# Order of work around the attention of a ViT layer: the queue of the shifted copies, a weight split behind a LayerNorm, the place of a normalisation, and idle products on TensorE

## The chip, the cores and the metric

The kernel runs on one core of one Trainium2 chip. The metric is the device time of one execution in microseconds. Engines are called by the profile's names: PE is TensorE (PEld its weight loads), DVE is VectorE, ACT is ScalarE, POOL is GpSimd, SP is SyncE, which here only starts DMAs.

## What is computed

Eight images of 128x128 pixels and three channels become 512 tokens of 192 features, and one transformer layer follows. Cut to what matters:

```python
tokens = concat(x, four one-pixel shifts of x) in 16x16 patches     # 512 tokens, 3840 values each
h  = layernorm(tokens) * gamma + beta, times w (3840x192), + b
n  = layernorm(h)                                                   # "LayerNorm one"
q, k, v = split(n @ qkv_w.T + qkv_b), 12 heads of 16
attn = q k.T * 16**-0.5, allowed where j % 8 == 0 and j <= i, or j == i, or j == i - 1
h  = h + softmax(attn) v @ out_w.T + out_b
f  = layernorm(h)                                                   # "LayerNorm two"
for e in range(8):                                                  # mixture of experts, two largest of eight
    h += weight_e * (gelu(f @ w1[e] + b1[e]) @ w2[e] + b2[e])       # 192 -> 768 -> 192
```

All values are float32. The key of the token just before (j == i - 1) matters for what follows: its value rows are the value rows moved down by one token.

## The kernel before

Each engine has one hand-written queue of instructions, and semaphores join the queues. An engine that waits holds up all that stands behind the wait in its queue. The 512 tokens are four tiles of 128 (`t` = 0 to 3), taken in two groups of two (`g` = 0, 1). Products that need more than one float32r pass are split into a high part (copied by ACT) and a low part (source less high part, by DVE or POOL).

The stages, in order: patch embedding (until about 37 us), its statistics and LayerNorm one per group, transposed q and k, values, sparse scores, softmax, the sum over values, the output projection, LayerNorm two, the router, then eight experts, in loops that SP, POOL, ACT, PE and DVE each walk in step. Nearly all of the time behind 95 us is the experts' products on PE.

What stands around the change:

- **SP** (L389 to L441). Behind the loads of experts 0 and 1 it waits for `s_sps` to reach 2, that is for both groups' scores to be complete on PE (`near_scores(1)`, L1007), and loads the biases of layer two, `b2_rows` (L423, L424). They lie in the memory of q, the key blocks and `near_t`, hence the wait. Behind that stand the **shifted values**: for each tile `t` it waits for `s_vtok` (ACT has copied the tile's values out of PSUM, `values(g)`, L693) and starts two DMAs from SBUF to SBUF that move 127 rows down by one token (L426 to L429). Then the loads of experts 2 to 7.
- **POOL** (L444 to L587). After its constants, `split_low_w1(pool, 0, 0)` (L538, operations at L315 and L320) makes the low parts of expert 0's first weights; then come the reciprocal roots: `st4[:, 5]` of the patches (L550), `rstd(0, g)` of LayerNorm one (L542); then `split_low_w2` (L555, operation at L329). `near_values(g)` (L557) waits for the exponentials and for the shifted copies of its group, multiplies and adds: two products at L562, one sum at L567.
- **DVE** (L1209 on). `patch_statistics(g)` (L1345: L1349, two at L1212, L1354), `less_mean`, `embedding`, `statistics`, `normalised(0, g)` (L1386), `low_parts`. For group 1, `key_blocks(0)` (L1399, it needs k of group 0 from PE) stands ahead of `normalised(0, 1)`. `outputs(g)` (L1466) waits for `near_values(g)`; then `residual(g)` with LayerNorm two's statistics.
- **ACT** (L590 on). `mask_x` (L677) is copied behind the high parts of expert 0's weights (`split_high`, L670 to L675). Of group 1, `high_parts(1, ...)` of the normalised tokens stands behind `values(0)`. Behind the attention, `last_columns_again` and `high_parts(g, s_at, ...)` (L739) serve the projection; a load of the Gelu table (L740) and three splits of expert 1 follow.
- **PE** (L770 on). `masks(0)`, `masks(1)` open the score banks (L980), then `transposes(0, n1, ...)` (L930, operation at L940), the product of the value bias (L1066), q and k of group 0, `values(0)`, `values(1)`, and only then the transposes of group 1. `keep_busy(3)` (L1016) issues three products whose result nobody reads; it stands three times around the projection.

Of the kernel before, what the change touches and what calls it, by code (L numbers as in the profile page):

```python
# [12 lines left out]
P = 128  # L13
PATCH = 16
LN_EPS = 1e-5
HEADS = 12
# [4 lines left out]
def vit_tower(nc, x, tok_gamma, tok_beta, tok_w, tok_b, qkv_w, qkv_b, out_w, out_b,  # L21
# [33 lines left out]
    with ExitStack() as ctx:  # L55
# [256 lines left out]
        def split_low_w1(pool, e, slot):  # L312
            st, ws = staged[slot], wsplit[slot]
            pool.wait_ge(s_w1hi, e * 2 + 1)
            nc.gpsimd.tensor_tensor(ws[:, W1L:W1L + F], st[:, 0:F], ws[:, W1H:W1H + F].bitcast(F32),  # L315
                                    ALU.subtract).then_inc(s_w1m, 1)

            pool.wait_ge(s_w1m, e + 1)
            pool.wait_ge(s_w1hi, e * 2 + 2)
            nc.gpsimd.tensor_tensor(ws[REM:P, W1R:W1R + F], st[REM:P, F:2 * F],  # L320
                                    ws[REM:P, W1R:W1R + F].bitcast(F32), ALU.subtract).then_inc(s_w1lo, 1)
            pool.wait_ge(s_w1lo, e + 1)
# [9 lines left out]
        def copy(o, a):  # L332
            return nc.scalar.activation(o, a, ACT.Copy)  # L333
# [55 lines left out]
        @block.sync  # L389
        def _(sp):  # L390
            wv = tok_w.rearrange("(p k) e -> p (k e)", k=SHIFTS * C)

            for c in range(C):
                sp.dma_start(early[:, c * QR * IMG:(c + 1) * QR * IMG],
                             x[:, c].rearrange("b (r q) w -> r b (q w)", q=QR)).then_inc(d_img[c], 16)
            sp.wait_ge(c_edge, 4)
            for half in range(2):
                for s in range(SHIFTS):
                    lo = half * P + OFF[s]
                    first, last = max(0, lo), min(2 * P, lo + P)  # L400
                    for a, z in pieces(first, last):
                        sp.dma_start(wsh[a - lo:z - lo, s, half],
                                     wv[a:z, s * C * D:(s + 1) * C * D]).then_inc(d_wsh[half][s], 16)


            sp.wait_ge(c_halo0, 1)
            pv = tok_w.rearrange("(k y x s c) e -> y x s c k e", k=2, x=PATCH, s=SHIFTS, c=C)

            last_row = ((PATCH - 1) * PATCH * SHIFTS + 1) * C
            for c in range(C):  # L410
                sp.dma_start(w_halo[QR * c:QR * (c + 1)], pv[:, 0, 1, c]).then_inc(d_halo_w, 16)
                sp.dma_start(w_halo[QR * (C + c):QR * (C + c + 1)], pv[:, PATCH - 1, 2, c]).then_inc(d_halo_w, 16)
                above_below = bass.AP(tensor=tok_w.tensor, offset=(3 * C + c) * D,
                                      ap=[[SHIFTS * C * D, PATCH], [last_row * D, 2], [1, D]])
                sp.dma_start(w_halo[64 + PATCH * c:64 + PATCH * (c + 1)], above_below).then_inc(d_halo_w, 16)
            sp.dma_start(tokb_row[:], tok_b.unsqueeze(0)).then_inc(d_tokb, 16)
            small_dmas(sp)

            sp.wait_ge(s_xt, XGROUPS)
            load_expert(sp, 0, 0)  # L420
            sp.wait_ge(s_ht, 4)
            load_expert(sp, 1, 1)
            sp.wait_ge(s_sps, G)  # L423
            sp.dma_start(b2_rows, b2.rearrange("e d -> (e d)").unsqueeze(0).broadcast_to([P, E * D])).then_inc(d_b2, 16)  # L424
            sp.wait_ge(s_first_cols, 2)
            for t in range(TT):  # L426
                sp.wait_ge(s_vtok, t + 1)
                for a, z in pieces(1, P):
                    sp.dma_start(vv[a:z, t, 1], vv[a - 1:z - 1, t, 0]).then_inc(d_prev[t], 16)  # L429

            with sp.Fori(1, E // 2) as i:
                for slot in range(2):

                    sp.wait_ge(s_w1lo, i * 2 + slot - 1)
                    sp.wait_ge(s_w2lo, i * 2 + slot - 1)
                    load_expert(sp, i * 2 + slot, slot)
            for t in range(TT):
                sp.wait_ge(s_acc, E * TT + t + 1)
                sp.dma_start(out[t * 2:t * 2 + 2].rearrange("b s d -> (b s) d"),
                             acc[:, t]).then_inc(d_out, 16)  # L440
            sp.wait_ge(d_out, 16 * TT)  # L441
# [3 lines left out]
        def _(pool):  # L445
# [89 lines left out]
            pool.wait_ge(s_beta, 1)  # L535
            nc.gpsimd.memset(vv[0:1, :, 1], 0.0).then_inc(s_first_cols, 1)
            nc.gpsimd.memset(qk_prod[:, :, 1, :, 0:1], 0.0).then_inc(s_first_cols, 1)
            split_low_w1(pool, 0, 0)  # L538

            def rstd(which, g):  # L540
                pool.wait_ge(s_ve, which * G + g + 1)
# [9 lines left out]
                if g == 0:  # L551
                    rstd(0, 0)
            rstd(0, 1)
            pool.wait_ge(s_nlo, 1)
            split_low_w2(pool, 0, 0)  # L555

            def near_values(g):  # L557
# [33 lines left out]
        def _(act):  # L591
# [35 lines left out]
            def small_high(n):  # L627
                rem, _, _, col = WGROUPS[n]
                act.wait_ge(s_watps, n + 1)
                width = 384 if col == 0 else SPAN - 384  # L630
                copy(wat[:, 2 if rem else 0, col:col + width], ps[:, WB[n], 0:width]).then_inc(s_wathi, 1)
# [13 lines left out]
            for c in range(C):  # L645
# [20 lines left out]
            nc.scalar.activation(st4[:, 1], ps[:, BETAB, 400:400 + 2 * TT:2], ACT.Copy,  # L666
                                 scale=1.0 / FEAT).then_inc(s_meansq, 1)
            small_high(2)
            act.wait_ge(d_stage[0], 16 * STAGE_DMAS)
            split_high(0, 0)  # L670
            split_high(0, 1)
# [1 line left out]
            copy(b1t[:], ps[:, WB[3], 400:400 + E * FC]).then_inc(s_wathi, 1)  # L673
            split_high(0, 2)
            split_high(0, 3)  # L675
            act.wait_ge(s_mask, 2)
            copy(mask_x[:], mask[:, :].unsqueeze(1).unsqueeze(1).broadcast_to([P, 2, HEADS, NS])).then_inc(s_maskx, 1)  # L677

            def high_parts(g, ps_ready, banks, dst, done):
                act.wait_ge(ps_ready, g + 1)  # L680
# [38 lines left out]
            act.wait_ge(d_bqk, 16 * BQK_DMAS)  # L719
            transposed_q(0)  # L720
            last_columns_again(0, 1, n1)
            values(0)
            high_parts(1, s_nt, NTB, nt, s_nhi)
            near_rows(0)
            transposed_q(1)
            exponentials(0)
# [44 lines left out]
        def _(pe):  # L771
# [241 lines left out]
                                          start=False, stop=(t == 1))  # L1013
                mm.then_inc(s_sps, 1)

            def keep_busy(count):  # L1016

                for _ in range(count):
                    nc.tensor.matmul(ps[:, N2B[1], :], wat[:, 0, 0:P], wat[:, 0, 0:512], start=True, stop=True)

            def transposed_p(g):

# [32 lines left out]
            pe.wait_ge(s_meansq, 1)  # L1055
            pe.wait_ge(s_watlo, 2)
            pe.wait_ge(s_bias, 1)
            masks(0)
            masks(1)
            transposes(0, n1, s_n, lambda t: t + 1, NTB, s_nt, s_ndup)  # L1060

            pe.wait_ge(s_watlo, 4)
# [9 lines left out]
            pe.wait_ge(s_nlo, 1)  # L1072
            transposed_q(0)
            transposed_k(0)
            values(0)
            values(1)
            pe.wait_ge(s_row, 1)
            transposes(1, n1, s_n, lambda t: t + 1, NTB, s_nt, s_ndup)
            strided_scores(0)
            near_by_heads(0)  # L1080

# [14 lines left out]
            strided_values(0)  # L1096
            repeated_v(2)
            repeated_v(3)
            constant_rows(0)
            transposed_p(1)  # L1100
            transposes(0, ao, s_ao, lambda t: t // 2 + 1, ATB, s_at, s_aodup)
            strided_values(1)
            constant_rows(1)
            projection(0)
            pe.wait_ge(s_vbd, TT)
            keep_busy(3)
            transposes(1, ao, s_ao, lambda t: t // 2 + 1, ATB, s_at, s_aodup)
            keep_busy(3)
            projection(1)
# [100 lines left out]
        def _(dve):  # L1210
# [213 lines left out]
            dve.wait_ge(d_rows, 16)  # L1424
            dve.wait_ge(s_vbias, 1)
            tt(const_row[:], ps[:, VBB, 0:D], outb_row[:], ALU.add).then_inc(s_row, 1)
            key_blocks(0)
            normalised(0, 1, h, n1)

            def near_products(g):  # L1430

# [200 lines left out]
```

## Time and profile before

| | us |
|---|---|
| median of 3 runs | 208.27 (207.12 to 212.69) |
| the profiled execution | 207.39 |
| its span, first to last instruction | 205.7 |
| PE busy in the span | 177.0 (86%) |
| DVE, ACT, POOL busy | 142.8, 115.5, 78.7 |
| mean granted clock of TensorE | 0.950 |

The profiled execution's own time is 1.7 us more than its span: that part lies around the instructions. Shares of busy time are means over stages with different limits, so the order of the work in the stage between 36 and 90 us has to be read from the chain of waits and the timelines.

### The profile page before, as it was taken

To read this page: it belongs to the slowest core of one execution; us is meant where nothing else is said; L and a number is where in the kernel's file an instruction comes from. 1 tells how busy PE (TensorE), PEld (TensorE's weight loads), DVE (VectorE), ACT (ScalarE), POOL (GpSimd) and SP (SyncE) were. 2 spreads that over 40 slices of the span, in tenths; PEclk is the share of its full clock that TensorE was granted. 3 is DMA by queue.
4 is the path that set the end of the run, shared out by engine and by line. 5 is a ranking of instruction groups with operands and counts; after the bars stand their busy time and mean duration, and the time that the engine had idled before them with its cause. 6 is when DMAs were issued, how large, how long until landed. Compare 5 with 4: busy or idle time off the path is not lost.

```text
span 205.7 us, 3447 instructions
## 1 busy us (share of the span) xinstructions
PE 177.0 (86%) x1131; PEld 152.3 (74%) x1131; DVE 142.8 (69%) x319; ACT 115.5 (56%) x206; POOL 78.7 (38%) x102
## 2 busy tenths in 40 slices
PE   0597799549889079689999999999999999999994
PEld 0584659439567038477798998999989999999894
DVE  4499973896582083546967886986878859868853
ACT  2498445521323220829567759679677596795540
POOL 7874001825000551129306624535366245363000
PEclk9999999957999655999999999999999999999999
DMA  6999998000004490000530062080450620000002
GB/s 127 227 325 286 244 249 176 8 0 2 0 3 121 122 237 18 0 3 0 153 116 3 0 184 83 13 253 4 121 146 0 193 75 2 0 3 0 0 0 77
DMA packets 14691, 18.38 MB, mean 89 GB/s; under 512 B 2435, under 2 KB 10744, under 8 KB 14678
## 3 DMA queue, kind: packets, MB, share of 16 engines
q1 hardware_dynamic: 14134, 18.19, 33.7%
q10 hardware_dynamic: 544, 0.03, 0.2%
q8 instruction: 6, 0.10, 0.2%
q14 instruction: 7, 0.06, 0.1%
HBM read 17.44 MB, written 0.39 MB: 87 GB/s over the span
## 4 chain that ended last, share of the span: by engine, by line
PE 71%; DVE 13%; ACT 5%; DMA 4%; issue 3%; POOL 2%; SPq 2%; DVEq 0%; POOLq 0%
PE ps L371 31%; PE ps L1137 15%; PE ps L1139 7%; DVE big_r L1212 3%; DMA early<-in_x 3%; PE ps L827 2%; PE ps L940 2%; DVE shifted L1436 2%; DVE merge L1283 1%; PE ps L1181 1%; PE ps L1180 1%; PE ps L1179 1%; DMA shifted<-shifted 1%; PE ps L1003 1%; SPq L429 1%
## 5 line engine op out<-in xcount | busy, mean ns | idle before, releaser
L371 PE MATMUL ps<-big_r,wsplit 128*128 128x512 f32 (+1 forms) x255 | 62.9, 383 | 0.0
L1137 PE MATMUL ps<-wsplit,big_r 128*128 128x384 f32 x168 | 49.8, 355 | 0.8 <-DVE big_r L1212 0.8
L1212 DVE TENSOR_TENSOR big_r<-early,big_r 128x512 fp32r<-128x512 f32 x48 | 38.4, 803 | 16.0 <-ACT big_r L333 15.6
L752 ACT ACTIVATE early<-ps,b1t 128x512 f32<-128x512 f32 x48 | 32.8, 682 | 29.9 <-PE ps L371 29.9
L371 PEld LDWEIGHTS ps<-big_r,wsplit 128*128 128x128 f32 x255 | 43.1, 188 | 6.4
L1139 PE MATMUL ps<-wsplit,big_r 128*128 128x192 f32 x168 | 42.1, 251 | 0.0
L1137 PEld LDWEIGHTS ps<-wsplit,big_r 128*128 128x128 f32 x168 | 31.5, 188 | 3.0 <-DVE big_r L1212 0.9
L1139 PEld LDWEIGHTS ps<-wsplit,big_r 128*128 128x128 f32 x168 | 32.0, 190 | 1.3
L333 ACT ACTIVATE big_r<-early 128x512 fp32r<-128x512 f32 x48 | 30.3, 632 | 1.5
L1547 DVE SCALAR_TENSOR_TENSOR merge<-sq,gates,merge 128x192 f32<-128x192 f32 x32 | 26.9, 865 | 0.0
L1571 DVE SCALAR_TENSOR_TENSOR t_a<-ps,gates,merge 128x192 f32<-128x192 f32 x28 | 10.4, 412 | 6.3 <-PE ps L1139 6.3
L315 POOL TENSOR_TENSOR wsplit<-stage,wsplit 128x768 fp32r<-128x768 f32 x4 | 7.4, 1844 | 18.8 <-ACT wsplit L333 18.8
L329 POOL TENSOR_TENSOR wsplit<-early,wsplit 128x1152 fp32r<-128x1152 f32 x4 | 11.6, 2910 | 5.8 <-ACT wsplit L333 5.6
L329 POOL TENSOR_TENSOR wsplit<-stage,wsplit 128x1152 fp32r<-128x1152 f32 x4 | 11.2, 2795 | 5.6 <-ACT wsplit L333 5.6
L315 POOL TENSOR_TENSOR wsplit<-early,wsplit 128x768 fp32r<-128x768 f32 x4 | 7.4, 1848 | 15.3 <-ACT wsplit L333 11.2
L333 ACT ACTIVATE wsplit<-stage 128x768 fp32r<-128x768 f32 (+1 forms) x16 | 11.8, 752 | 0.0
L333 ACT ACTIVATE wsplit<-early 128x768 fp32r<-128x768 f32 (+1 forms) x16 | 11.8, 749 | 0.0
L827 PE MATMUL ps<-wsplit,big_r 128*128 128x386 f32 (+1 forms) x32 | 10.0, 373 | 1.4 <-DVE wsplit L1212 1.4
L1576 DVE SCALAR_TENSOR_TENSOR merge<-ps,gates,t_a 128x192 f32<-128x192 f32 x28 | 10.3, 410 | 0.0
L784 PE MATMUL ps<-band,stage 128*128 128x128 f32 x16 | 3.8, 419 | 7.2 <-POOL column L480 6.8
L1212 DVE TENSOR_TENSOR big_r<-ps,big_r 128x512 fp32r<-128x512 f32 x10 | 6.8, 698 | 4.3 <-ACT big_r L333 4.3
L542 POOL TENSOR_TENSOR rs<-ve,neg_half 128x2 f32<-128x2 f32 x4 | 2.8, 699 | 17.0 <-DVE ve L1383 17.0
(223 smaller groups left out, 290.7 us busy)
## 6 DMA issues: line engine op xcount, KB each, us to landing
stage<-in_L_ffn_w SPq DMA_DIRECT2D x4, 576.0 KB, 6.1
early<-in_L_ffn_w SPq DMA_DIRECT2D x4, 576.0 KB, 5.5
shifted<-in_L_tok_w SPq DMA_DIRECT2D x6, 288.0 KB, 9.3
early<-in_x SPq DMA_DIRECT2D x3, 512.0 KB, 6.8
stage<-in_L_ffn_w SPq DMA_DIRECT2D x4, 384.0 KB, 3.8
stage<-in_L_ffn_w SPq DMA_DIRECT2D x8, 192.0 KB, 4.4
early<-in_L_ffn_w SPq DMA_DIRECT2D x4, 384.0 KB, 3.0
early<-in_L_ffn_w SPq DMA_DIRECT2D x8, 192.0 KB, 4.0
```

The source lines that it names most:

```text
L315: nc.gpsimd.tensor_tensor(ws[:, W1L:W1L + F], st[:, 0:F], ws[:, W1H:W1H + F].bitcast(F32), ALU.subtract).then_inc(s_w1m, 1)
L329: nc.gpsimd.tensor_tensor(w2v[:, :, 0:D], st[:, 2 * F:].rearrange("p (c n) -> p c n", c=FC), w2v[:, :, D:].bitcast(F32), ALU.subtract).the ...
L333: return nc.scalar.activation(o, a, ACT.Copy)
L371: mm = nc.tensor.matmul(dst, lhs, rhs, start=(first and n == 0), stop=(last and n == 4))
L752: nc.scalar.activation(gf[:, j % NG], ps[:, HPB[j % 4], :], ACT.Gelu, bias=b1t[:, bass.ds(k, 1)]).then_inc(s_gelu, 1)
L827: nc.tensor.matmul(ps[:, EMB0 + t, 0:LMH], xh[rows(ch), ch, tok], wlmh[rows(ch), ch, :], start=(ch == ORDER[0]), stop=False)
L1137: nc.tensor.matmul(ps[:, AB[t], 0:2 * D], g_hi[:, j % NG, tok], w2c, start=(f == 0), stop=False)
L1139: nc.tensor.matmul(ps[:, AB[t], D:2 * D], g_lo[:, j % NG, tok], w2c[:, D:], start=False, stop=(f == FC - 1)).then_inc(s_mm2, 1)
L1212: return nc.vector.tensor_tensor(o, a, b, op)
L1547: nc.vector.scalar_tensor_tensor(out=acc[:, t], in0=b2_rows[:, bass.ds(e * D, D)], scalar=gates[:, t, bass.ds(e, 1)], in1=acc[:, t], op0=A ...
L1571: nc.vector.scalar_tensor_tensor(out=t_a[:, t], in0=ps[:, AB[t], 0:D], scalar=gates[:, t, bass.ds(e, 1)], in1=acc[:, t], op0=ALU.mult, op1 ...
L1576: nc.vector.scalar_tensor_tensor(out=acc[:, t], in0=ps[:, AB[t], D:2 * D], scalar=gates[:, t, bass.ds(e, 1)], in1=t_a[:, t], op0=ALU.mult, ...
```

## The change

Seven moves and additions:

- SP starts the eight shifted copies ahead of the load of `b2_rows`.
- POOL makes the low parts of expert 0's first weights behind `rstd(0, 1)`; the wait for `s_nlo` there goes.
- ACT copies `mask_x` ahead of the splits of expert 0, and takes group 1's `high_parts` ahead of `values(0)`.
- PE issues six products that nobody reads ahead of the masks and two behind them (with a wait for the small weights' low parts, whose banks they overwrite).
- PE takes group 1's transposes ahead of `values(0)` and `values(1)`.
- PE takes `transposed_p(1)` ahead of `constant_rows(0)`, and one of the three `keep_busy(3)` goes (`keep_busy` gets a bank as an argument, which no call gives).
- DVE takes `normalised(0, 1)` ahead of `key_blocks(0)`.

```diff
--- before.py
+++ after.py
@@ -420,13 +420,13 @@
             load_expert(sp, 0, 0)
             sp.wait_ge(s_ht, 4)
             load_expert(sp, 1, 1)
-            sp.wait_ge(s_sps, G)
-            sp.dma_start(b2_rows, b2.rearrange("e d -> (e d)").unsqueeze(0).broadcast_to([P, E * D])).then_inc(d_b2, 16)
             sp.wait_ge(s_first_cols, 2)
             for t in range(TT):
                 sp.wait_ge(s_vtok, t + 1)
                 for a, z in pieces(1, P):
                     sp.dma_start(vv[a:z, t, 1], vv[a - 1:z - 1, t, 0]).then_inc(d_prev[t], 16)
+            sp.wait_ge(s_sps, G)
+            sp.dma_start(b2_rows, b2.rearrange("e d -> (e d)").unsqueeze(0).broadcast_to([P, E * D])).then_inc(d_b2, 16)
 
             with sp.Fori(1, E // 2) as i:
                 for slot in range(2):
@@ -535,7 +535,6 @@
             pool.wait_ge(s_beta, 1)
             nc.gpsimd.memset(vv[0:1, :, 1], 0.0).then_inc(s_first_cols, 1)
             nc.gpsimd.memset(qk_prod[:, :, 1, :, 0:1], 0.0).then_inc(s_first_cols, 1)
-            split_low_w1(pool, 0, 0)
 
             def rstd(which, g):
                 pool.wait_ge(s_ve, which * G + g + 1)
@@ -551,7 +550,7 @@
                 if g == 0:
                     rstd(0, 0)
             rstd(0, 1)
-            pool.wait_ge(s_nlo, 1)
+            split_low_w1(pool, 0, 0)
             split_low_w2(pool, 0, 0)
 
             def near_values(g):
@@ -666,6 +665,8 @@
             nc.scalar.activation(st4[:, 1], ps[:, BETAB, 400:400 + 2 * TT:2], ACT.Copy,
                                  scale=1.0 / FEAT).then_inc(s_meansq, 1)
             small_high(2)
+            act.wait_ge(s_mask, 2)
+            copy(mask_x[:], mask[:, :].unsqueeze(1).unsqueeze(1).broadcast_to([P, 2, HEADS, NS])).then_inc(s_maskx, 1)
             act.wait_ge(d_stage[0], 16 * STAGE_DMAS)
             split_high(0, 0)
             split_high(0, 1)
@@ -673,8 +674,6 @@
             copy(b1t[:], ps[:, WB[3], 400:400 + E * FC]).then_inc(s_wathi, 1)
             split_high(0, 2)
             split_high(0, 3)
-            act.wait_ge(s_mask, 2)
-            copy(mask_x[:], mask[:, :].unsqueeze(1).unsqueeze(1).broadcast_to([P, 2, HEADS, NS])).then_inc(s_maskx, 1)
 
             def high_parts(g, ps_ready, banks, dst, done):
                 act.wait_ge(ps_ready, g + 1)
@@ -719,8 +718,8 @@
             act.wait_ge(d_bqk, 16 * BQK_DMAS)
             transposed_q(0)
             last_columns_again(0, 1, n1)
+            high_parts(1, s_nt, NTB, nt, s_nhi)
             values(0)
-            high_parts(1, s_nt, NTB, nt, s_nhi)
             near_rows(0)
             transposed_q(1)
             exponentials(0)
@@ -1013,10 +1012,10 @@
                                           start=False, stop=(t == 1))
                 mm.then_inc(s_sps, 1)
 
-            def keep_busy(count):
+            def keep_busy(count, bank=N2B[1]):
 
                 for _ in range(count):
-                    nc.tensor.matmul(ps[:, N2B[1], :], wat[:, 0, 0:P], wat[:, 0, 0:512], start=True, stop=True)
+                    nc.tensor.matmul(ps[:, bank, :], wat[:, 0, 0:P], wat[:, 0, 0:512], start=True, stop=True)
 
             def transposed_p(g):
 
@@ -1055,8 +1054,13 @@
             pe.wait_ge(s_meansq, 1)
             pe.wait_ge(s_watlo, 2)
             pe.wait_ge(s_bias, 1)
+            pe.wait_ge(s_watlo, 3)
+            for _ in range(6):
+                nc.tensor.matmul(ps[:, SB[0], :], xh[:, 0, 0:P], xh[:, 0, :], start=True, stop=True)
             masks(0)
             masks(1)
+            for _ in range(2):
+                nc.tensor.matmul(ps[:, NTB[0], :], xh[:, 0, 0:P], xh[:, 0, :], start=True, stop=True)
             transposes(0, n1, s_n, lambda t: t + 1, NTB, s_nt, s_ndup)
 
             pe.wait_ge(s_watlo, 4)
@@ -1072,10 +1076,10 @@
             pe.wait_ge(s_nlo, 1)
             transposed_q(0)
             transposed_k(0)
+            pe.wait_ge(s_row, 1)
+            transposes(1, n1, s_n, lambda t: t + 1, NTB, s_nt, s_ndup)
             values(0)
             values(1)
-            pe.wait_ge(s_row, 1)
-            transposes(1, n1, s_n, lambda t: t + 1, NTB, s_nt, s_ndup)
             strided_scores(0)
             near_by_heads(0)
 
@@ -1096,14 +1100,13 @@
             strided_values(0)
             repeated_v(2)
             repeated_v(3)
+            transposed_p(1)
             constant_rows(0)
-            transposed_p(1)
             transposes(0, ao, s_ao, lambda t: t // 2 + 1, ATB, s_at, s_aodup)
             strided_values(1)
             constant_rows(1)
             projection(0)
             pe.wait_ge(s_vbd, TT)
-            keep_busy(3)
             transposes(1, ao, s_ao, lambda t: t // 2 + 1, ATB, s_at, s_aodup)
             keep_busy(3)
             projection(1)
@@ -1424,8 +1427,8 @@
             dve.wait_ge(d_rows, 16)
             dve.wait_ge(s_vbias, 1)
             tt(const_row[:], ps[:, VBB, 0:D], outb_row[:], ALU.add).then_inc(s_row, 1)
+            normalised(0, 1, h, n1)
             key_blocks(0)
-            normalised(0, 1, h, n1)
 
             def near_products(g):
```

## Rows read from the trace of the kernel before

**Rows 1.** Waits: who waited for whom: us in total, times, longest us.

```profile
POOL halo L562 <- DMA shifted<-shifted: 17.3, 1, 17.3
```

**Rows 2.** The chain that ended last, 62 to 90 us: start us, us, what.

```profile
63.79 0.33 SPq L424
...
64.24 0.59 SPq L429
...
66.44 2.40 DMA shifted<-shifted
...
69.07 1.70 POOL halo L562 x2
...
71.93 0.57 DVE halo L1212
...
77.30 2.38 PE ps L371 x10
...
81.90 0.60 ACT big_r L333
```

**Rows 3.** Timeline of ACT: start us, us, engine, line, operation, out<-in, count [idle].

```profile
63.39 0.49 ACT L333 ACTIVATE shifted<-ps 128x384 f32<-128x384 f32 x1 [0.77 <-PE ps L371]
```

**Rows 4.** Timeline of all engines, 36 to 44 us, same columns.

```profile
36.29 1.82 POOL L315 TENSOR_TENSOR wsplit<-stage,wsplit 128x768 fp32r<-128x768 f32 x1 [2.84 <-ACT wsplit L333]
...
37.08 1.25 DVE L1212 TENSOR_TENSOR st<-st 128x2 f32<-128x2 f32 x2
...
38.19 1.81 POOL L320 TENSOR_TENSOR wsplit<-stage,wsplit 64x768 fp32r<-64x768 f32 x1
38.36 1.67 DVE L1354 TENSOR_SCALAR st<-st 128x2 f32<-128x2 f32 x1
...
40.31 1.05 PE L980 MATMUL ps<-mask_x,band 128*128 128x240 f32 x4 [2.21 <-ACT mask_x L333]
...
42.90 0.39 DVE L1212 TENSOR_TENSOR st<-st 128x2 f32<-128x2 f32 x2
43.32 0.17 DVE L1354 TENSOR_SCALAR st<-st 128x2 f32<-128x2 f32 x1
43.57 0.76 POOL L550 TENSOR_TENSOR st<-st,neg_half 128x2 f32<-128x2 f32 x1
43.62 0.67 DVE L1390 TENSOR_SCALAR norm<-h,mv,rs 128x192 f32<-128x192 f32 x2
...
44.06 1.19 PE L940 MATMUL ps<-band,norm 128*128 128x128 f32 x4 [2.70 <-DVE norm L1390]
```

**Rows 5.** Timeline of POOL, 48 to 52 us.

```profile
48.48 0.69 POOL L542 TENSOR_TENSOR rs<-ve,neg_half 128x2 f32<-128x2 f32 x1 [4.15 <-DVE ve L1383]
49.14 2.65 POOL L329 TENSOR_TENSOR wsplit<-stage,wsplit 128x1152 fp32r<-128x1152 f32 x1
```

**Rows 6.** Timeline of DVE, 50 to 74 us.

```profile
50.29 0.73 DVE L1405 SCALAR_TENSOR_TENSOR sq<-ps,bqk,head_of_row 128x256 f32<-128x256 f32 x2 [1.63 <-PE ps L371]
50.95 1.25 DVE L1390 TENSOR_SCALAR norm<-h,mv,rs 128x192 f32<-128x192 f32 x2
52.12 1.64 DVE L1436 SCALAR_TENSOR_TENSOR shifted<-ps,bqk,sq 128x256 f32<-128x256 f32 x4
...
72.52 0.56 DVE L1212 TENSOR_TENSOR merge<-halo,rden 128x384 f32<-128x384 f32 x1
```

**Rows 7.** Timeline of PE, 53 to 85 us.

```profile
53.91 1.18 PE L1003 MATMUL ps<-shifted,head_of_row 128*32 128x256 f32 x8 [0.30 <-DVE shifted L1436]
...
79.47 1.53 PE L1019 MATMUL ps<-wat 128*128 128x512 f32 x3
...
83.37 1.33 PE L371 MATMUL ps<-wat,big_r 128*128 128x192 f32 x10 [0.45 <-DVE big_r L1212]
```

**Rows 8.** Stages: us, busy us of PE, PEld, DVE, ACT, POOL, granted clock, DMA.

```profile
41.00:49.00 8.00, 5.30 (x24) 4.56 (x23) 7.30 (x28) 1.11 (x3) 1.96 (x3) 0.57 0.00 0
...
68.90:82.50 13.60, 9.37 (x33) 6.63 (x34) 6.02 (x15) 1.81 (x4) 6.36 (x7) 0.50 0.44 110
```

## Prediction

> **What bounds the kernel now.** I read the page first: PE is busy nearly everywhere, but its granted clock falls twice, and both times lie around the attention. The view of stages shows the two places: a mean of 0.57 between 41 and 49 us, and 0.50, which is 1.2 of 2.4 GHz, from 68.9 to 82.5 us, although PE worked for 9.37 of those 13.6 us [rows 8]. Then I read the waits: the longest single one is POOL's, 17.3 us in `near_values(0)` for the shifted values [rows 1]. The chain says why: at 63.79 SP starts the load of layer two's biases, the moment that the scores of both groups are complete, and only then, from 64.24, the shifted copies; the fourth starts at 66.44 and takes 2.40 to land; POOL starts at 69.07, DVE's `outputs(0)` at 71.93 [rows 2]. The values of group 0 had long been there. So in the second half of the attention the order of SP's queue sets the end, and PE, idle meanwhile, pays for it with its clock: ten products of the projection take 2.38 us there [rows 2] and 1.33 once the clock is back [rows 7].
>
> Last, the timelines between 36 and 54 us. DVE's chain of statistics sets the end there, and POOL's weight split lies on it: two tiny instructions at L1212 and one at L1354 take from 37.08 to 40.03, while POOL runs its split; the same three for group 1 take from 42.90 to 43.49 [rows 4].
>
> **The change part by part.** I write the times of the new kernel on the scale of the old span.
>
> *Split behind LayerNorm one.* Without POOL's split beside them the three instructions take 0.59 instead of 2.95 us [rows 4]: 2.4 us less ahead of `normalised(0, 0)`, which then starts at 43.62 - 2.4 = 41.2. What follows on DVE up to `rstd(0, 1)` is DVE's own queue, one behind the other, so POOL's root of group 1 ends at 49.17 - 2.4 = 46.8 instead of 49.17 [rows 5].
>
> *Normalisation ahead of key blocks, beside the moved split.* The split does not vanish: its two operations, 1.82 and 1.81 us [rows 4], and the third, 2.65 [rows 5], now start right behind that root, at 46.8, in the same moment as `normalised(0, 1)`. The old trace shows what a split does to it: the two instructions at L1390 took 1.25 us beside the operation at L329 and ended at 52.20, where the pair of group 0 took 0.67 [rows 4, 6]. The first of them was released only when the split, begun at 49.14, was through at 51.79 [rows 5]. Key blocks beside the same split were not held: 0.73 for two [rows 6]. Their one big operand lies in PSUM, as do those of all that DVE does next. So it is `normalised(0, 1)` that the moved split can hit. From below: nothing, the pair ends at 46.83 + 0.67 = 47.5. From above: each of the two waits for one operation of the split, end about 50.6. I take one wait of 1.8, because POOL leaves a gap of 0.08 us between its first two operations (the first ended at 38.11, the second started at 38.19), in which DVE's second small instruction went through before [rows 4]; whichever of the two engines is first, one of the two instructions waits. The pair ends at about 48.6 + 0.1 + 0.3 = 49.0, instead of 52.20: 3.2 us earlier (without a wait 4.7, with two 1.6).
>
> A row speaks for no wait at all: the pair of group 0 took its plain 0.67 beside POOL's root at L550, which ran from 43.57 to 44.33 [rows 4]. The Trainium skill, SBUF — State Buffer, section "Who interferes with whom", says that a GpSimd instruction and a VectorE one that needs the shared port pair exclude each other for a whole instruction, whoever was first. By that rule the pair waits, and the sum is the one taken here; by the row at L550 alone it would be 1.6 us better. The root reads two elements per row and the split 768, so I side with the row at L329.
>
> *Key blocks and scores of group 0.* They now follow the pair instead of preceding it. Key blocks take 0.73; from the first of `near_products(0)` to the end of `near_by_heads(0)` it took 52.12 to 55.09 [rows 6, 7], so group 1's q starts at 49.0 + 0.7 + 3.0 = 52.7 by DVE. PE meanwhile has group 1's transposes, for which it waits now, and then the values and the strided scores; I put 52.9 for this queue, an estimate. Before it was 55.09: 2.2 us earlier. What waits behind PE's early wait is `values(0)`, and behind that SP's shifted copies of group 0, which POOL wants only when the exponentials of group 0 are there, behind all of these scores. ACT's `high_parts(1)` ahead of `values(0)` follows PE's new order and costs nothing more.
>
> *Idle products and the mask.* Three such products took 1.53 us at half clock [rows 7], eight would be 4.1, and at the full one about half, 2.1. The time for them is what PE idles before the transposes: these start at 44.06 - 2.4 = 41.7, the work before ends at 38.1, the masks take 1.05 [rows 4], which leaves 2.5. So at the full clock they are hidden, since the wait for `normalised(0, 0)` outlasts them; at half clock they would make it 1.6 late. They follow the embedding's products without a pause. The mask's copy comes early enough for the masks to follow them at once. The gain, a clock that doesn't fall at 41 us, brings the value bias and q and k of group 0 forward, but key blocks now wait for the pair that ends at 49.0, so I count nothing for it.
>
> *Shifted copies first.* Group 0's copies start as soon as its values are there, so `outputs(0)` no longer waits. Late next is group 1: its values leave ACT at 63.88 [rows 3], now 2.2 earlier at 61.7. From there, all from [rows 2]: first to fourth copy 2.2, landing 2.4, POOL's start 0.2, POOL to DVE's start 2.9 (69.07 to 71.93), `outputs` 1.15 (71.93 to 73.08 [rows 6]), then ACT's copy, PE's transposes and the start of `high_parts(1)`, 1.0. Sum 9.9: `high_parts(1)` starts at 71.6 instead of 81.90, 10.3 earlier. It used to wait in PE's queue behind slow projection and idle products. The order of `transposed_p(1)` and `constant_rows(0)` and the missing `keep_busy(3)` work in the same place, PE's queue ahead of group 1's transposes; with projection(0) at 1.33 that queue is through at about 69.2 (an estimate), ahead of the 70.6 that `outputs(1)` sets, so they get nothing of their own; at half clock it would be through 2 to 3 us later and set the end by about 1. On DVE `residual(0)` now stands between `outputs(1)` and `low_parts(1)`, which costs about 0.1.
>
> The biases' load is moved past eight issues: it starts near 64.6, and its first reader is the first expert, behind LayerNorm two and the router. The load of expert 2 behind it moves forward, too. Hidden, both.
>
> Behind `high_parts(1)` come table load, splits and LayerNorm two in the same order as before, and then the experts, at full clock throughout. They move as a block. Sum: 10.3 - 0.1 = 10.2 us off the profiled execution's 207.39 gives 197.2. That execution lies 0.9 below the median shown and 0.3 above the lowest run; I add 0.3 for a median and predict 197.5 us.
>
> **The rivals.**
>
> 1. *The split is not in the way*: both normalisations pass. 1.6 more gained, 195.9. For it speaks L550, against it L329 and the three instructions at 37 to 40 us.
> 2. *The split stops both*: 1.6 less, 199.1. Possible if POOL takes up its second operation ahead of DVE's second. By the skill's rule, in the section named above, this hangs on the order of starts alone.
> 3. *The clock falls in the new gap.* PE has nothing to do from about 47 until the pair is through at 49. If the clock then drops, the values, scores and q and k of group 1 run at half, as the projection did (2.38 for 1.33). Some 1.5 us lost here, and about 1 if it is low around the projection: 198.5 to 200. For it: PE idled 2.21 and 2.70 us around the masks [rows 4] before the 0.57 of rows 8. Against: here full work lies on both sides.
> 4. *Slower than before*: the same fall, but lasting. The longest low stretch is 13.6 us [rows 8], and at half clock that loses at most 6.8 of the 10.2 gained. To lose by 2% it would have to last some 28 us, through the scores and into the experts. The trace shows no such stretch.
> 5. *The shift isn't what group 1 waits for*: if its copies land late (twice the 2.4 us, as other traffic may cause) or projection(0) is late as well, 2.4 and 1 go, 200.9. Even with all of LayerNorm's gain gone the queue still gives some 8.
>
> **How the numbers follow.** One stop of the pair, clock mostly high: 0.56, 197.5, its own range 196.3 to 198.7. Rival 1: 0.12. Rival 2: 0.11. Rival 3: 0.14. Rival 5: 0.05. Rival 4: 0.02. The range reaches from rival 1 with landing 0.5 faster (195.3, rounded to 195.0) up to the upper end of rivals 2 and 3 with something of a spread, 200.8; outside lie rival 4, part of 5, and mixtures of 2 and 3. A measurement of this kernel can tell about 2% from no change, 4.2 us here. Faster by more than that means under 204.1, which all but rival 4 and the worst mixtures give: 0.94 faster, 0.04 same, 0.02 slower.
>
> **What would show it.** The three instructions at 37 us take 0.6; one instruction at L1390 of group 1 lasts about 2 us beside the split at L315, ending near 49; group 1's q starts near 53; SP's first shifted copy starts near 51, not 64; POOL's wait of 17.3 is gone, its second wait for a copy ends near 66.6; ACT's `high_parts(1)` of the attention starts near 71.6; the granted clock stays high from 41 to 49, and mostly from 60 to 75. The forecast is wrong if both instructions of the pair wait, if the clock drops behind 47 us, or if something else than copies, POOL and DVE ends the wait of group 1's transposes.

## The result, and the profile after

| | before | after |
|---|---|---|
| median of 10 runs, us | 208.29 (206.82 to 212.69) | 204.38 (200.2 to 206.83) |
| ratio, with 95% interval | | 0.970 (0.964 to 0.976) |
| the profiled execution, us | 207.39 | 204.49 |
| its span, us | 205.7 | 202.7 |

The change is faster, by 3.0% in the ratio and 1.9% by the medians. The ratio goes by executions at the higher granted clock alone: of the changed kernel's ten, two took 200.2 and 200.4 us at a mean clock of 0.982 and 0.983, six took 204.3 and more at 0.941 to 0.958, and the profiled one, 0.958, is like these six. Against the forecast, 197.5 us with 195.0 to 200.8, a gain of 10.8 became one of 3.9 by the medians.

First the two parts of the profile that say whether the copies did what they should: the waits (who for whom, us in total, times, longest) and the chain (start, us, what) of the changed kernel.

```profile
POOL raw L561 <- DMA shifted<-shifted: 7.9, 1, 7.9
POOL halo L561 <- ACT pr L704: 7.7, 1, 7.7
```

```profile
67.85 0.50 ACT shifted L333
68.37 0.51 SPq L427
...
70.38 1.96 DMA shifted<-shifted
...
72.55 1.71 POOL raw L561 x2
...
75.45 0.57 DVE raw L1215
...
77.86 0.61 ACT big_r L333
```

The wait of [rows 1] is gone: POOL's first product now waits for the exponentials, and only the second group waits for a copy, which starts right behind ACT's copy of the values at 68.37. From the end of that copy, 68.35, to ACT's `high_parts(1)` at 77.86 it takes 9.5 us; the forecast summed 9.9 for the same stretch [rows 2, 3]. So the reader can hold on to this: the part of the chain behind the values is as forecast. It only begins at 68.35 and not at 61.7.

Why it begins late stands in the timelines of DVE and POOL (start, us, engine, line, operation, out<-in, count, idle before).

```profile
37.91 0.16 DVE L1352 TENSOR_SCALAR st<-ps 128x2 f32<-128x2 f32 x1 [0.81 <-PE ps L828]
38.11 0.36 DVE L1215 TENSOR_TENSOR st<-st 128x2 f32<-128x2 f32 x2
38.50 0.17 DVE L1357 TENSOR_SCALAR st<-st 128x2 f32<-128x2 f32 x1
...
47.85 3.74 DVE L1393 TENSOR_SCALAR norm<-h,mv,rs 128x192 f32<-128x192 f32 x2 [0.54 <-POOL rs L541]
51.51 0.72 DVE L1408 SCALAR_TENSOR_TENSOR sq<-ps,bqk,head_of_row 128x256 f32<-128x256 f32 x2
```

```profile
47.12 0.70 POOL L541 TENSOR_TENSOR rs<-ve,neg_half 128x2 f32<-128x2 f32 x1 [4.15 <-DVE ve L1386]
47.78 1.81 POOL L315 TENSOR_TENSOR wsplit<-stage,wsplit 128x768 fp32r<-128x768 f32 x1
49.67 1.80 POOL L320 TENSOR_TENSOR wsplit<-stage,wsplit 64x768 fp32r<-64x768 f32 x1
```

The three small instructions of the statistics are free of the split: 0.56 us from 38.11 instead of 2.95 [rows 4]. But the pair of `normalised(0, 1)` takes 3.74 us. Its first instruction ends 0.1 us behind the split's first operation, at 49.7, its second 0.1 us behind the second operation, at 51.6. POOL is not slowed: 1.81 and 1.80, where it took 1.82 and 1.81 in its old place [rows 4].

The second loss is PE's clock. The stages (us, busy us of PE, PEld, DVE, ACT, POOL, granted clock, DMA) and the timeline of PE:

```profile
48.00:50.00 2.00, 0.34 (x3) 0.14 (x1) 2.00 (x2) 0.26 (x1) 1.92 (x2) 1.00 0.02 4
50.00:52.00 2.00, 0.51 (x4) 0.27 (x4) 2.00 (x3) 0.26 (x1) 1.87 (x2) 1.00 0.00 0
52.00:54.00 2.00, 2.00 (x14) 1.83 (x15) 2.00 (x6) 0.60 (x1) 2.00 (x1) 0.64 0.00 0
54.00:56.00 2.00, 2.00 (x20) 1.09 (x20) 0.40 (x1) 0.49 (x1) 0.24 (x1) 0.50 0.04 10
...
62.00:64.00 2.00, 2.00 (x13) 1.77 (x11) 1.32 (x4) 0.00 (x0) 1.92 (x3) 0.80 0.00 0
...
76.00:78.00 2.00, 1.26 (x5) 1.25 (x6) 1.90 (x8) 0.45 (x2) 0.00 (x0) 0.61 1.05 280
```

```profile
45.58 2.61 PE L371 MATMUL ps<-nt,wat 128*128 128x256 f32 x20 [0.75 <-DVE nt L1215]
...
51.64 0.62 PE L939 MATMUL ps<-band,norm 128*128 128x128 f32 x3 [1.49 <-DVE norm L1393]
...
55.09 2.06 PE L1002 MATMUL ps<-shifted,head_of_row 128*32 128x256 f32 x8
57.08 2.50 PE L371 MATMUL ps<-nt,wat 128*128 128x256 f32 x10
...
79.33 2.42 PE L371 MATMUL ps<-wat,big_r 128*128 128x192 f32 x10 [0.22 <-DVE big_r L1215]
```

PE worked 0.85 of the 4 us from 48 to 52, while DVE stood in front of the split. Behind that gap the clock falls to 0.50 and stays there until about 62.8. `near_by_heads(0)` takes 2.06 us, where it took 1.18 [rows 7], and group 1's q, ten products, 2.50. It falls again while PE waits for group 1's outputs, and `projection(1)` takes 2.42, where it had 1.33 [rows 7].

The difference to the forecast can be added up from these rows. From the first instruction of the statistics to `high_parts(1)` the old kernel took 45.0 us (36.89 to 81.90), the forecast 34.7 (to 71.6), the new one 40.0 (37.91 to 77.86), 5.2 more than forecast: 1.6 in the pair, 1.6 from its end at 51.6 to group 1's q at 57.1 (forecast 3.9, measured 5.5), 2.4 from there to the end of the values' copy (8.8 before, 11.2 now), less 0.4 behind it. Another 1.2 is lost between `high_parts(1)` and the experts, most of it in `projection(1)`, and 1.0 because the embedding of this execution ended later. 10.2 less 7.4 is 2.8; the profiled executions differ by 2.9.

This stretch, from the first instruction of the statistics to `high_parts(1)`, is also the better measure for the experiments: the statistics start at 36.5 us in one profile and at 40.3 in another whose code is the same up to there.

### The profile page after: what moved, and what is told of

The parts are those of the page before. It is cut to its first block, busy times and chain, and to the rows that moved or that the text cites. A ratio compares the mean times of both kernels' runs of the same rounds, so it can differ in the third digit from the quotient of the medians.

```text
span 202.7 us, 3458 instructions
## 1 busy us (share of the span) xinstructions
PE 182.9 (90%) x1136; PEld 158.0 (78%) x1136; DVE 142.7 (70%) x319; ACT 115.5 (57%) x206; POOL 78.2 (39%) x102
## 4 chain that ended last, share of the span: by engine, by line
PE 71%; DVE 11%; issue 6%; DMA 5%; POOL 2%; SPq 2%; ACT 1%; DVEq 0%; POOLq 0%; ACTq 0%
PE ps L371 31%; PE ps L1140 16%; PE ps L1142 7%; DMA early<-in_x 4%; DVE big_r L1215 4%; PE ps L826 2%; PE ps L1002 2%; PE ps L939 1%; PE ps L1184 1%; PE ps L1183 1%; PE ps L1182 1%; DVE merge L1286 1%; DVE norm L1393 1%; PE ps L828 1%; PE ps L783 1%
## 5 line engine op out<-in xcount | busy, mean ns | idle before, releaser
L329 POOL TENSOR_TENSOR wsplit<-early,wsplit 128x1152 fp32r<-128x1152 f32 x4 | 11.6, 2904 | 5.8 <-ACT wsplit L333 5.6
L329 POOL TENSOR_TENSOR wsplit<-stage,wsplit 128x1152 fp32r<-128x1152 f32 x4 | 11.2, 2797 | 5.8 <-ACT wsplit L333 5.6
L315 POOL TENSOR_TENSOR wsplit<-early,wsplit 128x768 fp32r<-128x768 f32 x4 | 7.4, 1853 | 15.3 <-ACT wsplit L333 11.1
L320 POOL TENSOR_TENSOR wsplit<-early,wsplit 64x768 fp32r<-64x768 f32 x4 | 7.4, 1847 | 4.8 <-ACT wsplit L333 4.7
```

The costliest lines, as they stand in the source:

```text
L329: nc.gpsimd.tensor_tensor(w2v[:, :, 0:D], st[:, 2 * F:].rearrange("p (c n) -> p c n", c=FC), w2v[:, :, D:].bitcast(F32), ALU.subtract).the ...
```

## The experiments

**Theory A:** the moved split stops both instructions of the pair, and the gap which this makes on PE lets the clock fall. **Rival B:** the new order on PE, transposes ahead of values, makes the gap. **Rival C:** neither is on the path.

### The split out of the pair's way

```diff
             rstd(0, 1)
+            pool.wait_ge(s_n, TT)
             split_low_w1(pool, 0, 0)
```

> The changed kernel, with one more wait on POOL: the split of expert 0's first weights starts only when both normalisations of group 1 are through. Theory A (the moved split stops both instructions of the pair, 3.74 us for two instead of 0.67, and PE's clock falls in the gap that this makes, half clock from about 52.7 to 62.6): the pair takes 0.7, group 1's transposes start 3.1 us earlier, the clock stays, and the 10 us at half clock give 4 more back: 197.5 us. Rival B (PE idles there because the transposes stand ahead of the values, with or without the split, and the clock falls all the same): 3 us, 201.5. Rival C (neither is on the path, the copies set the end): 204.4, no change.

Measured: 196.77 us (194.28 to 198.42), ratio 0.943 (0.933 to 0.954). Timeline, DVE and POOL, and stages:

```profile
46.43 0.67 DVE L1394 TENSOR_SCALAR norm<-h,mv,rs 128x192 f32<-128x192 f32 x2 [0.54 <-POOL rs L541]
...
47.18 1.83 POOL L315 TENSOR_TENSOR wsplit<-stage,wsplit 128x768 fp32r<-128x768 f32 x1 [0.79 <-DVE norm L1394]
```

```profile
52.00:54.00 2.00, 2.00 (x18) 2.00 (x17) 1.01 (x3) 1.23 (x3) 1.70 (x1) 1.00 0.18 49
68.00:70.00 2.00, 2.00 (x7) 1.14 (x6) 1.78 (x7) 1.27 (x3) 0.58 (x1) 0.56 1.03 216
```

The pair takes 0.67, the clock stays at 1.00 behind it, and one line of code is worth 7.6 us by the medians; by the ratios it is 2.6 points, 5.5 us of 208.3, with intervals that lie apart. In the profiles the stretch takes 32.3 us instead of 40.0: the pair ends 3.1 us earlier, and from there to the end of the values' copy it is 4.4 us less. Rivals B and C would have had 201.5 and 204.4. The clock still falls once, around the projection.

### The gap filled, the pair still stopped

```diff
             pe.wait_ge(s_row, 1)
+            keep_busy(12, NTB[1])
             transposes(1, n1, s_n, lambda t: t + 1, NTB, s_nt, s_ndup)
```

> The changed kernel, with twelve products whose result nobody reads on PE between k of group 0 and group 1's transposes, 2.8 us at the full clock, so that PE works while the pair is stopped. The split still stops the pair. Theory A: the clock no longer falls behind 52, the pair still takes 3.7; 4 to 4.5 us of the loss come back: 200. Rival B': the clock falls anyway, or the products only push the transposes back: 204.4 or a little more. If the pair alone were the loss (3.1) and the clock cost nothing: 204.4.

Measured: 198.95 us (198.73 to 203.78), ratio 0.951 (0.939 to 0.964). Timeline:

```profile
46.52 3.80 DVE L1394 TENSOR_SCALAR norm<-h,mv,rs 128x192 f32<-128x192 f32 x2 [0.54 <-POOL rs L541]
...
46.69 2.90 PE L1018 MATMUL ps<-wat 128*128 128x512 f32 x12
```

The pair takes 3.80 as before, PE works through, the clock stays at 1.00 until 70 us, and 5.4 us come back by the medians, 4.3 in the stretch (35.6 us). So of the two losses the clock is the larger, and it is lost to the gap and not to the split itself, which still stands beside the pair here.

### One stop, the forecast's own case

```diff
             pool.wait_ge(s_w1m, e + 1)
+            pool.wait_ge(s_n, TT)          # only for expert 0
             pool.wait_ge(s_w1hi, e * 2 + 2)
```

> The changed kernel, with the wait for both normalisations between the first and the second operation of the split, so that exactly one of the pair can be stopped: the case that the forecast took for the likeliest. Its own sum: the pair takes 2.2 us, 197.5 us. If one stop makes a gap on PE long enough for the clock to fall behind it: 200 to 201. If the stop itself is what costs (no clock): 196.8 with none, 204.4 with two, so halfway only if each costs the same, 200.5.

Measured: 199.17 us (197.95 to 200.86), ratio 0.956 (0.947 to 0.964). Timeline:

```profile
50.17 2.14 DVE L1395 TENSOR_SCALAR norm<-h,mv,rs 128x192 f32<-128x192 f32 x2 [0.54 <-POOL rs L543]
...
52.44 1.84 POOL L322 TENSOR_TENSOR wsplit<-stage,wsplit 64x768 fp32r<-64x768 f32 x1 [0.54 <-POOL wsplit L315]
```

The pair takes 2.14, the forecast had 2.2. This execution's embedding ended late, at 40.24; from there to `high_parts(1)` at 74.24 it is 34.0 us, where the forecast had 34.7, and the clock does not fall behind the pair, where PE waits once, for 1.67 us. The forecast's sum holds for the case for which it was made. Where the 1.7 us between 199.2 and 197.5 come from is left open by this one profile, of an execution of 200.9; what it loses against the forecast stands in the late start and in `projection(1)` at half clock (2.42).

### PE's order undone

```diff
             transposed_k(0)
+            values(0)
+            values(1)
             pe.wait_ge(s_row, 1)
             transposes(1, n1, s_n, lambda t: t + 1, NTB, s_nt, s_ndup)
-            values(0)
-            values(1)
```

(and ACT's `values(0)` ahead of `high_parts(1, ...)`)

> The changed kernel with values(0) and values(1) back ahead of group 1's transposes on PE, and ACT's copy of the values back ahead of group 1's high parts. The split still stops the pair. Theory A: 1.2 us of work fill the gap and are off the path behind it: at least 1.2 less, 203, and if they are enough to hold the clock, 199. Rival B (the order on PE makes the gap): 199 for certain, the clock holds. If the order gains something of its own: 204.4 or more.

Measured: 201.35 us (199.57 to 203.59), no ratio. Stages:

```profile
50.00:52.00 2.00, 1.01 (x11) 0.77 (x11) 2.00 (x5) 1.11 (x3) 1.87 (x2) 0.88 0.00 0
52.00:54.00 2.00, 1.70 (x18) 0.83 (x15) 1.62 (x4) 0.12 (x1) 1.46 (x1) 0.50 0.18 49
```

In its profile the pair takes 3.76 and the clock falls all the same. The values in the gap are too little to hold it, so rival B, 199 for certain, falls. The 3 us less than 204.4 are within the spread of both kernels; what the order by itself is worth stays open. DVE's order (`normalised(0, 1)` ahead of the key blocks) and the mask's place were not undone by themselves.

### The split in its old place

```diff
             nc.gpsimd.memset(qk_prod[:, :, 1, :, 0:1], 0.0).then_inc(s_first_cols, 1)
+            split_low_w1(pool, 0, 0)
...
             rstd(0, 1)
-            split_low_w1(pool, 0, 0)
+            pool.wait_ge(s_nlo, 1)
```

> The changed kernel with the split of expert 0's first weights back in its old place, ahead of the reciprocal roots; all else as changed. Theory A: the statistics at 37 us are stopped again (2.4 us), and the pair, which now comes right behind the root, is stopped once, by the third operation of the split (2.65 us), not twice: 2.4 more and 1.2 less than the changed kernel, 205.5, with the clock falling behind the pair. If moving the split is worth its 2.4 with nothing lost: 206.8. If the moved split costs more in its new place than in the old: under 204.4.

Measured: 200.65 us (199.31 to 205.9), ratio 0.957 (0.943 to 0.971). Timeline:

```profile
49.37 2.96 DVE L1394 TENSOR_SCALAR norm<-h,mv,rs 128x192 f32<-128x192 f32 x2 [0.54 <-POOL rs L542]
```

```profile
44.00:46.00 2.00, 1.79 (x7) 1.59 (x8) 1.94 (x6) 1.07 (x3) 0.49 (x1) 0.52 0.00 0
...
50.00:52.00 2.00, 0.00 (x0) 0.00 (x0) 2.00 (x2) 0.00 (x0) 1.93 (x1) 1.00 0.00 0
```

Expected was 205.5: a miss. The statistics are stopped again, for 2.7 us, and the pair once by the operation at L329, as said, and the pair ends 1.9 us later behind the start of the statistics than in the changed kernel. But the clock falls at 44 us, where PE's work is through before the pair ends all the same, and not behind the pair, though PE has nothing at all to do from 50 to 52; that gives 4.4 back up to the end of the values' copy. So what the two places cost by themselves is 1.9 us in favour of the new one, and what turns it round is where the clock falls. By the medians the old place is 3.7 better; the ratios' intervals overlap.

### The copies alone, and the rest alone

```diff
             sp.wait_ge(s_ht, 4)
             load_expert(sp, 1, 1)
-            sp.wait_ge(s_sps, G)
-            sp.dma_start(b2_rows, ...).then_inc(d_b2, 16)
             sp.wait_ge(s_first_cols, 2)
             for t in range(TT):
                 ...
+            sp.wait_ge(s_sps, G)
+            sp.dma_start(b2_rows, ...).then_inc(d_b2, 16)
```

> The kernel before, with nothing but the load of layer two's biases moved behind the shifted copies. The forecast's term for this part was 8.1 (10.3 less the 2.2 of LayerNorm): 200.2 us. Rival: group 1's transposes are paced by PE's queue at half clock, not by the copies, and the gain is 4 or less: 204.

Measured, the kernel before with this alone: 202.13 us (199.63 to 206.58), ratio 0.966 (0.953 to 0.980). That lies between the forecast's 200.2 and the rival's 204; in the profiles the part that the copies set, from the end of the values' copy to `high_parts(1)`, takes 9.3 us instead of 18.0, 8.7 less.

The same lines put back in the changed kernel:

> The changed kernel with the load of layer two's biases back ahead of the shifted copies: all other edits alone. The forecast gave them 2.2 us (208.3 less 2.2: 206). By the runs so far (copies alone 202.1, all edits 204.4, the split's old place 200.7) the others cost about 2: 210.

Measured: 212.19 us (209.66 to 213.19), ratio 1.010 (0.999 to 1.020). Between this and the changed kernel's 0.970 lie 4.0%, 8.3 us of 208.3, and the forecast's term for the copies was 8.1; done alone they gave 6 to 7. The part that the copies set is 7.1 us longer here (16.6 for 9.5). The other edits together, forecast at 2.2 us gained, lose up to 2% or nothing. The pair takes 3.73 in this profile, too, and the clock falls to 0.50 behind it.

### The copies and the split, without the other edits

Both edits in the kernel before: the copies first, and the split behind the pair with the wait of the first experiment.

> The kernel before with two edits: the load of layer two's biases behind the shifted copies, and the split of expert 0's first weights behind both normalisations of group 1. No idle products, PE's and DVE's orders as before. If the copies (6.1 measured alone) and the split off the statistics (2.4 by the rows at 37 to 40 us) add up: 199.5 us. If idle products and the new orders are what holds the clock, it falls at 41 us as before and the split's 2.4 are partly lost in PE's queue: 201. If the other edits give nothing: 196.8, as the changed kernel with the split behind the pair.

Measured: 199.69 us (199.18 to 200.85), ratio 0.955 (0.944 to 0.966). That is 2.4 less than the copies alone by the medians, with intervals that overlap. The sum that was expected, 199.5, came out, but in part by luck: in the profiles the pair ends 3.4 us earlier than with the copies alone (11.9 us behind the start of the statistics, not 15.3), and nearly all of it is lost again, since `projection(0)` runs at half clock here (2.45 us for 1.36): the stretch takes 36.1 us and 36.3. The remaining 2.9 us to 196.77 are what the other edits gave once the split is out of the way, again with intervals that overlap; in the profiles most of the difference stands in that projection.

### Idle products, there and here

```diff
             pe.wait_ge(s_vbd, TT)
+            keep_busy(3)
             transposes(1, ao, ...)
```

on top of the first experiment.

> The changed kernel with the split behind the pair and the three idle products ahead of the second transposes of the projection put back (they lie where PE waits for group 1's outputs). In the first such kernel the clock stood at 0.56 and 0.58 between 68 and 72 us, and projection(1) took 2.00 us instead of 1.33. If the products hold the clock there: 0.7 to 1 less than 196.8, 195.9. If they stand in the way of the transposes or the clock falls all the same: 196.8 or up to 0.7 more.

> The changed kernel with the split behind the pair and the projection's idle products back, once more, on the same chip as the run without the products around the masks. 195.2 as before, and the smallest spread of all versions, since no gap of its chain is left for the clock to fall in ahead of LayerNorm two.

Measured: 195.22 us (194.15 to 196.35), ratio 0.933 (0.921 to 0.945), and again 194.93 (194.10 to 197.33), 0.933 (0.927 to 0.940). These are the lowest medians of all versions: 6.7% under the kernel before, 3.7 points better than the changed one. In both profiles the clock holds through the projection, and `projection(1)` takes 1.33 us, 2.00 in the first experiment. But then it falls behind, in the router, where it had held in the first experiment's profile:

```profile
76.00:78.00 2.00, 2.00 (x12) 2.00 (x11) 0.00 (x0) 0.02 (x1) 0.00 (x0) 0.50 0.04 8
```

From `high_parts(1)` to the router's result on DVE (`lg`) it takes 13.8 and 13.5 us, 12.4 in the first experiment. So the medians are 1.6 and 1.8 us lower than 196.77, but the intervals overlap, and in the profiles the fall was moved and not avoided. The smallest spread was expected; it is not, the version with only two edits has less.

The same version without the eight products around the masks:

> The changed kernel with the split behind the pair and the projection's idle products back, without the six and two products around the masks. The forecast counted nothing for them. If they hold the clock from 41 us on and q, k and the value bias of group 0 then end before the pair is through, the clock falls near 41 here and 1 to 2 us are lost: 196.5 to 197.5. If they give nothing: 195.2.

Measured: 196.38 us (195.52 to 198.97), ratio 0.940 (0.934 to 0.946). That is 1.4 us more than the second run with them, and just under the expected 196.5 to 197.5; the intervals overlap. The clock falls near 44 us without them (0.53 in 44 to 46), so they do hold it there. But that is worth little: of the 1.0 us by which the stretch is longer (33.1 for 32.1), 0.2 is there at group 1's q. The other 0.8 stands in `projection(0)`, which ran at half clock here (2.42 us for 1.36), with the same code and the same work of PE in front of it.

### The copies in two queues

```diff
             values(1)
+            act.wait_ge(s_vtok, TT)
+            for a, z in pieces(1, P):
+                act.dma_start(vv[a:z, TT - 1, 1], vv[a - 1:z - 1, TT - 1, 0]).then_inc(d_prev[TT - 1], 16)
             exponentials(1)
```

(and SP's loop over three tiles)

> As the run before this one, and the last tile's two shifted copies are started by ACT, right behind its copy of the values, not by SP behind the third tile's. If group 1's copies are what group 1's outputs wait for (four starts in a row, 1.9 to 2.2 us, and 2 us of landing): 1.4 us less, 194.5. If PE's projection of group 0 sets the time of the second transposes: no change, or 0.3 more for ACT's delayed exponentials.

Measured: 199.35 us (195.17 to 201.12), no ratio. A miss: the copies do land earlier (from the statistics' start to POOL's second product 26.1 us, with one queue 27.2), but in the profile PE's `projection(0)` runs at half clock and ends later than the outputs:

```profile
64.13 1.69 POOL L562 TENSOR_TENSOR raw<-shifted,pr 128x384 f32<-128x384 f32 x2 [5.83 <-DMA shifted<-shifted]
```

```profile
68.93 2.38 PE ps L371 x10
```

Even the one execution with its mean clock at 1.000 took 195.17, 1.0 more than the best of one queue. What the profile does show is a new wait ahead of the fall, for ACT's exponentials, which now stand behind the starts of the two copies:

```profile
63.74 0.43 PE L1028 MATMUL ps<-band,pr 128*120 128x128 f32 x2 [0.58 <-ACT pr L705]
```

That this wait brought the fall isn't shown.

## Why the prediction was wrong, step by step

- **Shifted copies first**: right in mechanism and size. Forecast 9.9 us from values to `high_parts(1)`, measured 9.5. As a term it was 8.1; measured in this part 8.7 alone and 7.1 when undone, by the ratios 7.0 and 8.3.
- **Split behind LayerNorm one, 2.4 us off the statistics**: right where it was read, 0.56 for 2.95 [rows 4].
- **"I take one wait of 1.8, because POOL leaves a gap of 0.08 us ... in which DVE's second small instruction went through before"**: the step that failed first. Both instructions waited, 3.74 us for the forecast's 2.2, which was rival 2 at 0.11. The row it leaned on was of an instruction with two elements per row; the pair's have 192. And the same rows show each of the two operations of the split stopping an instruction, the first L1212 until 38.1, the second L1354 until 40.0 [rows 4]. With one stop enforced the sum held (34.0 us for 34.7).
- **Nothing counted for the clock, rival 3 at 0.14**: the larger miss. The two rivals were priced apart, 1.6 and 1.0 to 2.5, and given separate chances, but the second stop is what made the gap long: with one stop the clock held, with two it fell. Together they cost 6.8 us in the profile, not 2.6 to 4.1: 1.6 in the pair, 4.0 behind it and 1.2 around `projection(1)`. The clock stayed at half for 10 us, through the values and scores of group 0 and q and k of group 1, all on the path.
- **The row at L329 against the row at L550**: siding with L329 was right. The Trainium skill, SBUF — State Buffer, section "Who interferes with whom", says that whoever issues first gets the shared port pair for the whole instruction and the other blocks fully. The first stop agrees: POOL began at 47.78, DVE at 47.85, and DVE waited. Of the second stop the records leave it open, as DVE's begins at 49.63, just ahead of POOL's at 49.67, and DVE waited all the same. Beside the root at L550 the rule did not come out: POOL's root began at 43.57, the pair at 43.62, and the pair took its plain 0.67 [rows 4].
- **The missing `keep_busy(3)`, "they get nothing of their own"**: not borne out. Without it the clock fell around `projection(1)`, 1.1 us in the changed kernel's profile; how much of this its return gives back is not certain.
- **The eight idle products, nothing counted**: about right. The clock held at 1.00 from 36 to 52 us, and leaving them out costs 0.2 us at group 1's q.
- **The shape of the range**: it ended at 200.8, with the mixture of rivals 2 and 3 left outside, and this mixture is what came. (Its lower end, 195.9 less 0.5, is 195.4 and not 195.3; rounded to 195.0 it changes nothing.) That the fall behind the pair also sets the changed kernel's executions apart, 200.2 to 206.8, is only argued, without a trace at 200.

## What to carry to other kernels

When an instruction is moved to run beside another engine, look at the first thing that the other engine does there: the split cost 2.4 us beside the statistics and 3.1 beside the pair, and one semaphore wait in front of the moved work was worth more than the move. Price a stall on a path together with the clock of the engine that idles behind it: here 3.1 us of stop brought 4.4 more by the clock. And when a long wait goes, look for the next gap before idle products are taken away.

## What was not expected of the hardware

A GpSimd subtraction from SBUF (128x768, 1.81 us, then 64x768, 1.80) stopped two VectorE instructions in a row, 0.67 us of work in 3.74, over a gap of 0.08 between the two, and took no longer for it. A VectorE instruction of two elements per row had passed such a gap in the kernel before; that its shortness let it pass is argued, not shown.

Stretches of PE that look alike don't always cost the clock. With the values first PE worked 1.79 of the 4 us from 48 to 52, and the clock fell to 0.50 behind; with the split in its old place it worked 1.88 of the same 4 us, and the clock stood at 1.00 behind. And with and without the products around the masks PE worked 11.3 of the 12 us ahead of `projection(0)`, in the same order, and the clock held in the one execution and fell in the other.
